# Routing and expert phases: bias products by whole rows, last rows on VectorE, bf16 tables, fills moved to the tail, and unread products ahead of the first gather

## What was changed

- The bias: 65 products with one column each (and the transposed b1) become one product that loads b1 and eight products of 512 columns that add ln_b through w1, six before the inverse of the order and two after it; four transposes and a copy bring the result to b1T. The rescaling of w1 by ln_g goes from the start of the expert phase to the end of the first routing phase.
- The rows: the last eight tiles of normalised rows go from ScalarE to VectorE. alpha is computed ahead of the ranks and stored behind each row as eight numbers, of which only its own expert's isn't zero (a row has 138 numbers, before 132); the operation of each pair that masked alpha goes.
- The tables at_hi and at_lo are laid out with the tile number innermost and made from bf16 operands; a table of numbers for it is filled by ScalarE in the setup.
- The fill of k_op goes from VectorE in the setup to GpSimd; the fills of mask_qk, o_sb and v_aug (fill_outputs, one of five fills for each step) go from the start to the last seven pairs of the first expert phase.
- In both expert phases eight products of 512 columns, whose result nobody reads, stand ahead of the first transpose, and the first pair's product comes after the second tile's transpose, before after the third's.

```diff
-ROW = D + 4
-ALPHA, SLOPE, SHIFT, EXPERT = D, D + 1, D + 2, D + 3
+ROW = D + 2 + E
+SLOPE, SHIFT, ALPHAS = D, D + 1, D + 2
@@ setup_phase, VectorE @@
-            for k_op in sh.k_op[0:2]:
-                nc.vector.memset(k_op[:], 1.0).then_inc(dve_fill, 1)
...
             link(nc.vector.tensor_copy(sh.cgbT[:, 0:3 * E], sh.bank[0][:, 0:3 * E]))
+            dve.wait_ge(sh.const_ready, 3)
+            one_of = sh.em8[:].rearrange("p (e o) -> p e o", o=1).to_broadcast([P, E, E])
+            other = sh.em8[:].rearrange("p (o e) -> p o e", o=1).to_broadcast([P, E, E])
+            link(nc.vector.tensor_tensor(sh.shift_of[:], one_of, other, ALU.is_equal))
+            link(nc.vector.tensor_tensor(sh.shift_of[:], sh.shift_of[:],
+                                         sh.cgbT[:, 2 * E:3 * E].rearrange("p (o e) -> p o e", o=1).to_broadcast([P, E, E]),
+                                         ALU.mult))
+        @blk.scalar
+        def _(act):
+            act.wait_ge(sh.const_ready, 2)
+            nc.scalar.activation(sh.number[:], sh.row128[:].rearrange("p (q o) -> p q o", o=1).to_broadcast([P, P, NT]),
+                                 ACT.Copy).then_inc(number_ready, 1)
+            act.wait_ge(number_ready, 1)
@@ route_phase, VectorE @@
-            link(nc.vector.tensor_reduce(sh.rows[:, :, EXPERT], cand[:], axis=AX.X, op=ALU.min))
-            nc.vector.tensor_tensor(onehot[:], cand[:], over_e(sh.rows[:, :, EXPERT]), ALU.is_equal) \
-              .then_inc(onehot_ready, 1)
+            link(nc.vector.tensor_reduce(cmin[:], cand[:], axis=AX.X, op=ALU.min))
+            nc.vector.tensor_tensor(onehot[:], cand[:], over_e(cmin[:]), ALU.is_equal).then_inc(onehot_ready, 1)
             dve.wait_ge(rstd_ready, NCHUNK)
             nc.vector.tensor_tensor(score[:], sh.mx[:], norm.rstd[:], ALU.mult).then_inc(score_ready, 1)
+            dve.wait_ge(exp_ready, 1)
+            link(nc.vector.tensor_scalar(ex[:], sh.exp_mx[:], 2.0, 2.0, ALU.mult, ALU.add))
+            link(nc.vector.reciprocal(alpha[:], ex[:]))
+            dve.wait_ge(onehot_ready, 1)
+            nc.vector.tensor_tensor(sh.rows[:, :, ALPHAS:ALPHAS + E], onehot[:], over_e(alpha[:]), ALU.mult) \
+              .then_inc(alpha_ready, 1)
             dve.wait_ge(rank_ready, 1)
...
...
-            for c in range(NCHUNK):
-                nc.vector.tensor_tensor(at_lo[:, chunk(c), :], sh.row128[:].rearrange("p (o n) -> p o n", o=1)
...
-                if c == 0:
-                    dve.wait_ge(exp_ready, 1)
-                    nc.vector.tensor_scalar(ex[:], sh.exp_mx[:], 2.0, 2.0, ALU.mult, ALU.add).then_inc(ex_ready, 1)
-                if c == 1:
-                    dve.wait_ge(ex_ready, 1)
-                    nc.vector.reciprocal(sh.rows[:, :, ALPHA], ex[:]).then_inc(alpha_ready, 1)
+            over_s = lambda x: x.rearrange("p (o t) -> p o t", o=1).to_broadcast([P, NT, NT])
+            nc.vector.tensor_tensor(at_hi[:, 0, :, :], sh.number[:, 0:NT, :], over_s(hi[:]), ALU.is_equal).then_inc(hi_ready, 1)
             dve.wait_ge(hi_ready, 1)
+            nc.vector.tensor_tensor(at_hi[:, 1, :, :], at_hi[:, 0, :, :], over_s(sh.tile_id[:]), ALU.mult).then_inc(hi_ready, 1)
+            for c in range(LO_PARTS):
+                at = slice(LT * c, LT * (c + 1))
+                nc.vector.tensor_tensor(at_lo[:, :, at], sh.number[:, :, at], lo[:, at].rearrange("p (o t) -> p o t", o=1)
+                                        .to_broadcast([P, P, LT]), ALU.is_equal).then_inc(lo_ready, 1)
+            dve.wait_ge(scale_ready, NCHUNK)
+            for t in range(CT * (NCHUNK - 1), NT):
+                ins = nc.vector.tensor_scalar(sh.rows[:, t, 0:D], sh.x[:, t, :], both[:, t:t + 1], norm.shift[:, t:t + 1],
+                                              ALU.mult, ALU.add)
+            ins.then_inc(last_rows, 1)
...
             if f:
...
+            else:
+                for i in range(E):
+                    dve.wait_ge(inner_done, i + 1)
+                    nc.vector.tensor_scalar(sh.w1[:, i, :], sh.w1[:, i, :], sh.cgbT[:, E + i:E + i + 1], None, ALU.mult) \
+                      .then_inc(sh.scaled, 1)
@@ route_phase, GpSimd @@
+            if f == 0:
+                for k_op in sh.k_op[0:2]:
+                    ins = nc.gpsimd.memset(k_op[:], 1.0)
+                link(ins)
             first_power(0)
@@ route_phase, ScalarE @@
             if f == 0:
                 rows(1)
-                act.wait_ge(b1_ps, 1)
-                nc.scalar.activation(sh.b1T[:].rearrange("p c e -> p e c"), ps_b1[:, 0:E * FC]
-                                     .rearrange("p (e c) -> p e c", c=FC), ACT.Copy).then_inc(b1_ready, 1)
-                act.wait_ge(b1_ready, 1)
             else:
                 rows(2)
             act.wait_ge(hi_ready, 1)
-            nc.scalar.activation(at_hi[:, :, 2, :], at_hi[:, :, 0, :], ACT.Copy, scale=sh.part_id[:]) \
+            nc.scalar.activation(at_hi[:, 2, :, :], at_hi[:, 0, :, :], ACT.Copy, scale=sh.part_id[:]) \
               .then_inc(hi_parts, 1)
             if f == 0:
                 rows(2)
-            rows(3)
+                act.wait_ge(inner_done, E)
+                nc.scalar.activation(bias_rows[:], ps_bias[0:E, :], ACT.Copy).then_inc(bias_ready, 1)
+                act.wait_ge(bias_ps, 1)
+                nc.scalar.activation(sh.b1T[:].rearrange("p c e -> p (c e)"), ps_biasT[:, 0:FC * E], ACT.Copy) \
+                  .then_inc(bias_ready, 1)
@@ route_phase, SyncE @@
             for c in range(NCHUNK):
                 sp.wait_ge(back_ready, 1)
-                sp.wait_ge(xn_ready, c + 1)
+                sp.wait_ge(*((last_rows, 1) if c == NCHUNK - 1 else (xn_ready, c + 1)))
@@ route_phase, TensorE @@
+            def shifted(experts):
+                for e in experts:
+                    nc.tensor.matmul(ps_bias[0:E, :], sh.shift_of[:, e, :], sh.w1[:, e, :], start=False,
+                                     stop=(e == E - 1)).then_inc(inner_done, 1)
+            EARLY = 6
             if f == 0:
                 pe.wait_ge(sh.inner_loads, 16 * INNER_LOADS)
-                nc.tensor.matmul(ps_b1[:, 0:E * FC], sh.b1rows[:], sh.ident[0:E * FC, 0:E * FC], start=True, stop=False)
-                for e in range(E):
-                    for c in range(FC):
-                        ins = nc.tensor.matmul(ps_b1[:, e * FC + c:e * FC + c + 1], sh.w1[:, e, c * P:(c + 1) * P],
-                                               sh.cgbT[:, 2 * E + e:2 * E + e + 1], start=False,
-                                               stop=(e == E - 1 and c == FC - 1))
-                ins.then_inc(b1_ps, 1)
+                nc.tensor.matmul(ps_bias[0:E, :], sh.ident[0:E, 0:E], sh.b1rows[:], start=True, stop=False)
+                shifted(range(EARLY))
...
-                ins = nc.tensor.matmul(invp[:, 0:2 * NT], at_lo[:, t, :],
-                                       at_hi[:, t, 1:3, :].rearrange("p a s -> p (a s)"),
+                ins = nc.tensor.matmul(invp[:, 0:2 * NT], at_lo[:, :, t],
+                                       at_hi[:, 1:3, :, t:t + 1].rearrange("p a s o -> p (a s o)"),
                                        start=(t == 0), stop=(t == NT - 1))
             ins.then_inc(inverse_ready, 1)
+            if f == 0:
+                shifted(range(EARLY, E))
+                pe.wait_ge(bias_ready, 1)
+                for c in range(FC):
+                    ins = nc.tensor.transpose(ps_biasT[:, c * E:(c + 1) * E], bias_rows[:, c * P:(c + 1) * P],
+                                              sh.ident[0:E, 0:E])
+                ins.then_inc(bias_ps, 1)
@@ expert_phase, ScalarE @@
-            if f == 0:
-                nc.scalar.activation(sh.mask_qk[0:P // 2, :, :], sh.before[0:P // 2, :].rearrange("p (o q) -> p o q", o=1)
...
-                fill_outputs(nc, serial(act, Steps(act_step)), sh)
-            for i in range(3):
-                transposed(i)
-            for p in range(2):
-                low_hidden(p)
+            transposed(0)
+            transposed(1)
+            low_hidden(0)
+            transposed(2)
+            low_hidden(1)
...
+                if f == 0 and p >= NT:
+                    fill_step(p - NT)
@@ expert_phase, VectorE @@
+            flat = xg.rearrange("p t c -> p (t c)")
...
             if f == 0:
-                dve.wait_ge(sh.inner_loads, 16 * INNER_LOADS)
-                for i in range(E):
-                    nc.vector.tensor_scalar(sh.w1[:, i, :], sh.w1[:, i, :], sh.cgbT[:, E + i:E + i + 1], None, ALU.mult) \
-                      .then_inc(scaled, 1)
...
+                alpha = flat[:, bass.ds(e[p] * (ROW + 1) + (NT - 1 - p) * ROW + ALPHAS, 1)]
                 dve.wait_ge(half_ready, last_tile(p) + 1)
-                nc.vector.tensor_scalar(masked_alpha[p % 2][:], row[:, EXPERT:EXPERT + 1], sh.pair_mark[:, p:p + 1],
-                                        row[:, ALPHA:ALPHA + 1], ALU.is_equal, ALU.mult).then_inc(alpha_masked, 1)
...
```

(108 more changed lines are left out.)

6 lines of the change are left out of this document (removed).

## The program it belongs to

```python
x = x + 0.5 * ffn(layernorm(x));  x = x + attention(layernorm(x));  x = x + 0.5 * ffn(layernorm(x))
def ffn(x):                                   # 8 experts, each 128 -> 512 -> 128
    eid = argmax(x @ centroids.T)             # one expert for each token
    alpha = sigmoid(sum(x * centroids[eid]))
    xln = xn * ln_g[eid] + ln_b[eid]          # xn: x normalised
    return x + alpha * (relu(xln @ w1[eid] + b1[eid]) @ w2[eid] + b2[eid])
```

## The kernel as it stood

| stretch, us | what | PE | DVE | ACT | POOL | clock |
|---|---|---|---|---|---|---|
| 0 to 11 | setup, first tiles | 3.28 | 8.12 | 2.75 | 3.20 | 1.00 |
| 11 to 22 | routing 1, affinities | 8.19 | 9.14 | 8.17 | 10.26 | 1.00 |
| 22 to 47.3 | routing 1, order and stores | 16.36 | 12.26 | 10.71 | 11.30 | 0.51 |
| 47.3 to 55.2 | expert phase 1, up to its first product | 1.40 | 6.87 | 5.03 | 5.61 | 0.50 |
| 80 to 142 | expert phase 1, most of its pairs | 56.89 | 37.39 | 27.23 | 35.68 | 1.00 |
| 700 to 762 | expert phase 2, most of its pairs | 52.80 | 35.59 | 24.84 | 34.93 | 0.98 |

### One profiled run, no edit

One profiled execution on the slowest core, in us unless ns is written; L12 is line 12 of the kernel. 1 busy time (PEld: TensorE's weight loads), 2 busy tenths in 40 slices (PEclk: granted clock), 3 DMA queues, 4 the chain that ended last, 5 costly groups with the idle time before them and its releaser, 6 DMA issues. The chain is left out here.

```text
span 762.3 us, 18811 instructions
## 1 busy us (share of the span) xinstructions
PE 653.1 (86%) x5879; PEld 384.7 (50%) x5879; DVE 572.7 (75%) x1374; ACT 482.1 (63%) x888; POOL 334.9 (44%) x535
## 2 busy tenths in 40 slices
PE   5729999467399999999999999999999876189996
PEld 3729888345133444344443444444443254079885
DVE  7745656376498999999999999999999118546555
ACT  4456553079108778887788778787788846346541
POOL 5737764359512332324232342323322217577744
PEclk9559999879558999999999999999999998589999
DMA  8536544226501111111011100111010000366541
GB/s 266 172 118 204 179 158 143 71 91 195 188 14 47 33 33 30 47 46 33 24 39 47 46 24 26 46 46 41 25 30 4 2 1 2 133 191 182 176 141 62
DMA packets 42532, 63.98 MB, mean 84 GB/s; under 512 B 8939, under 2 KB 20451, under 8 KB 42438
## 3 DMA queue, kind: packets, MB, share of 16 engines
q1 hardware_dynamic: 38342, 54.26, 21.8%
q0 software_dynamic: 4096, 8.53, 4.4%
HBM read 27.03 MB, written 15.22 MB: 55 GB/s over the span
## 5 line engine op out<-in xcount | busy, mean ns | idle before, releaser
L1190 DVE TENSOR_REDUCE block_max<-psum 128x4 f32<-128x512 f32 x576 | 360.2, 684 | 17.3 <-PE psum L1241 7.4
L1149 ACT ACTIVATE a_probs<-psum 128x1024 f32<-128x1024 f32 (+1 forms) x320 | 285.3, 940 | 50.9 <-PE psum L1271 46.0
L1241 PE MATMUL psum<-k_op,q_op 64*128 64x128 bf16 (+2 forms) x1280 | 179.3, 272 | 15.2 <-PEq L744 12.2
L1106 POOL TENSOR_SCALAR_AFFINE_SELECT a_probs<-a_probs 128x512 f32<-128x512 f32 x128 | 80.1, 636 | 247.3 <-ACT a_probs L1149 247.2
L1241 PEld LDWEIGHTS psum<-k_op,q_op 64*128 64x128 bf16 x1280 | 81.0, 96 | 155.1 <-DVE block_max L1190 126.0
L1296 PE MATMUL psum<-a_probs,v_aug 128*32 128x512 f32 (+3 forms) x1536 | 156.5, 500 | 2.3 <-ACT a_probs L1149 1.1
L1271 PE MATMUL psum<-q_op,k_op 64*128 64x512 bf16 (+3 forms) x768 | 131.7, 331 | 3.4 <-ACT a_probs L1149 2.0
L619 ACT ACTIVATE e_hT<-psum,b1T 128x128 f32<-128x128 f32 x156 | 48.7, 363 | 83.5 <-PE psum L707 82.7
L707 PE MATMUL psum<-y_sb,e_w 128*128 (+1 forms) x624 | 91.5, 293 | 8.0 <-DVE e_hT L651 3.1
L651 DVE TENSOR_SCALAR e_hT<-psum,b1T 128x128 f32<-128x128 f32 x156 | 47.5, 346 | 63.3 <-PE psum L707 51.4
L707 PEld LDWEIGHTS psum<-y_sb,e_w 128*128 128x128 f32 x624 | 79.0, 199 | 19.3 <-issue 16.8
(11 more groups left out here) (150 smaller groups left out, 701.4 us busy)
## 6 DMA issues: line engine op xcount, KB each, us to landing
e_w<-w_sb SPq DMA_DIRECT2D x78, 256.0 KB, 2.7
row_dram<-att_sb SPq DMA_DIRECT2D x8, 528.0 KB, 3.4
q_dram<-q_parts SPq DMA_DIRECT2D x8, 384.0 KB, 2.9
k_dram<-q_parts SPq DMA_DIRECT2D x8, 384.0 KB, 3.5
q_op<-q_dram SPq DMA_DIRECT2D x32, 96.0 KB
k_op<-k_dram SPq DMA_DIRECT2D x96, 32.0 KB
q_op<-q_dram SPq DMA_DIRECT2D x96, 32.0 KB
k_op<-k_dram SPq DMA_DIRECT2D x32, 96.0 KB
```

What stands on the lines that cost most here:

```text
L1106: nc.gpsimd.affine_select(out=block, in_=block, compare_op=ALU.is_ge, fill=0.0, base=0, pattern=[[0, 2], [0, 2], [1, P]], channel_multipli ...
L1149: nc.scalar.activation(probs[u % 2][:, pair, :, cols], scores[pair].rearrange("p (h q) -> p h q", q=QW)[:, :, cols], ACT.Exp, scale=SCALE) ...
L1190: nc.vector.tensor_reduce(places(ring[i][1]), ring_bank[i % NBANK].rearrange("p (a q) -> p a q", q=P), axis=AX.X, op=ALU.max).then_inc(rin ...
L1241: ins = nc.tensor.matmul(bank[:, col:col + width * P], q_op[g][rows, h // 2, t * P:(t + 1) * P], k_op[g][rows, h // 2, j * P:(j + width) * ...
```

## Expected

It took chains, not an engine's total, to bound the kernel: stored rows end routing phases, then expert phases run at TensorE's pace. Gains of 5.5 + 2.5 + 3 + 2, or 13 us, gave 750.5 us, between 745.5 and 757.

## Timing with the edit

The edit saved 2.7% of the run time.

The kernel after takes 742.75 us (median of 4 runs, 740.96 to 745.33) against 763.49 us: a ratio of 0.9725, 95% interval 0.9689 to 0.976, or 20.7 us less. The prediction was 750.5 us, between 745.5 and 757. The profiled execution took 745.33 us, its span is 743.6 us; against the span before that is 18.7 us, and the table says where they were gained. Each row gives the start of one event in the two traces.

A forecast was written before the change was run, and what follows sets the result against it.

The forecast's parts named there:

- the operation removed from each pair gives nothing: Expert phases' pairs: dropping VectorE's operation that masked alpha was to gain nothing, since VectorE isn't the limit there.
- the expert phase runs at TensorE's pace: Both expert phases: each begins with a gather, then runs at TensorE's pace, so the first product's gain stays to the end.
- The bias products, predicted at 5.5 us: First routing phase: products out of ScalarE's way and rows split, first gather at about 42.5 us, not 48.06: about 5.5 us.
- The second routing phase, predicted at 2.5 us: Second routing phase: GpSimd's last numbers sooner beside shorter bf16 tables, but last rows queue on VectorE behind them: 2.5 us.
- The order of the first pair, the early scaling of w1 and the unread products: Start of both expert phases: first product sooner by 2 and 1 us, unread products about 1 us in each phase.
- The unread products, predicted at 1 us in each phase: Start of both expert phases: first products run at half clock; unread products may give back about 1 us in each.
- The rival: In 78 pairs alpha's computed address delays VectorE 0.25 us, TensorE waits: 19.5 us more, 770 us; chance of slower 0.04.
- the last term: Expert phases' pairs: the operation removed from each pair, counted as no gain.

## Afterwards

### Why the prediction was wrong

**The main cause.** The gain of 20.7 us has two large parts. One is the operation that VectorE no longer does in each pair: taken out of the kernel before alone, it gained 11.2 us. The other is ScalarE's wait for the bias products: put behind the last rows in the kernel before, nothing else changed, it gained 7.0 us. Both at once in the kernel before gave 745.8 us beside 742.75 us for the whole change; what is left of it is worth about 3 us by these two medians, or 1.6 us by the ratios 0.9746 and 0.9725 of 764 us, and their intervals overlap. That rest is a difference: in the profiled executions the kernel after is some 6 us shorter outside the expert phases' pairs than the kernel with the two edits, and its pairs are 6.5 us longer (77.20 and 76.85 us, against 73.41 and 74.11 us).

**The step that failed: "the operation removed from each pair gives nothing, since VectorE isn't the limit there".** The direction of the total was right, and this step made it too small. It stands beside the prediction's premise that the expert phase runs at TensorE's pace, and it names no row; VectorE's busy time in the table before, 37.39 of 62 us, looks like slack. But a pair's work on VectorE is a loop: the hidden operation (bias and relu of half of the first product, 0.61 us), the masking (0.26 us), the sum with b2 (0.28 us), a wait for it (0.24 us), the update of the rows (0.35 us), beside which the queue loads the expert's number, and 0.48 us in which the queue works out addresses from it. By the starts in the trace this loop, whose operations overlap in part, took 2.05 us in the kernel before; TensorE took 1.97 us a pair while nothing held it. VectorE therefore fell behind by 0.08 us a pair; when the two buffers for the first product were used up, TensorE had to wait for it, and the pairs from there to the last few ran at about 2.3 us, because in most of them the load took 0.5 to 0.6 us and not 0.30 us and outlasted the update.

Without the operation the loop takes 1.98 us (not 1.8: the masking overlaps its neighbours, and the wait for the sum grows from 0.24 to 0.34 us). A gain of 0.07 us in the loop is small; what pays is that the slow pace begins 11 pairs later in the first expert phase and 8 in the second (single slips of 0.3 us, as from 73.27 to 75.60 us in the kernel after, took part in bringing it on; their cause was not tried). In the profiled executions that is 7.89 us of 18.7. An operation of the same form put back into the kernel after cost 12.9 us; and with VectorE's load of the expert number, and the register work behind it, moved into the wait for the sum the pairs keep 1.97 us to the end and the kernel takes 732.18 us. That VectorE's loop sets the pace is shown so from both sides. Why the load takes 0.30 us in the early pairs and 0.57 us in the later ones was not tried.

The Trainium skill's page "Perfetto Trace Analysis", section "Per-engine timelines", says that the reported time of an instruction of VectorE runs from its start in the ALUs to the acknowledged write, so that the wait for a semaphore and the spreading of its update lie outside. The trace agrees: the update starts 0.34 us after the end of the sum it waits for, and this time, some 0.15 us of the queue's register work included, is in no busy share.

**The bias products, predicted at 5.5 us for the first routing phase.** The mechanism was right, ScalarE's late rows held the stores. The phase gained 7.39 us. With the wait alone moved the gather came 5.47 us earlier, which is the size predicted. More came from GpSimd's last numbers, for which the first store waits and which the prediction counted in the second phase only: they ended at 31.20 us and not at 34.24 us, and the first store went out at 31.29 us, before at 34.32 us. The setup ended 1.07 us earlier, but at GpSimd's last shift only 0.21 us of that was left (28.34 us, before 28.55 us). From the first store to the gather it took 9.38 us and not the 8.3 us of the second routing phase before: the stores had landed at 38.20 us, but the phase now ends with the bias, whose last copy runs from 39.23 to 39.43 us.

**The second routing phase, predicted at 2.5 us.** 3.37 us were gained: the kernel after is 11.74 us ahead at the score behind attention and 15.11 us ahead at the first gather. The stores start 4.75 us earlier after that score, since GpSimd's last numbers no longer run beside the tables (five operations in 1.6 us, before 6.4 us); 1.38 us go back, because the last rows on VectorE end at 645.27 us, 5.7 us after the first store was issued. The tables did get shorter, at_hi from 1.23 to 0.69 us for 1024 elements. The Trainium skill's page "VectorE: DVE Perf Modes", section "What auto-detection actually checks", gives as a condition for the doubled rate that every tensor is 16-bit with step ±1. The traces agree: with bf16 beside f32 the same 1024 elements took 1.23 us.

**The order of the first pair, the early scaling of w1 and the unread products, predicted at 5 us together.** From first gather to first second product only 0.51 us and 0.23 us were gained. With one tile fewer ahead of it and w1 scaled earlier the first product did come sooner after the gather, by 1.09 and 1.14 us where 2 and 1 us were predicted. But 0.58 and 0.91 us of it went back before the first second product, ahead of which the first products of three pairs stand: in phase 1 all three ran at half clock (2.05, 1.92 and 1.82 us; before, the third took 1.47 us), in phase 2 the second took 2.07 us and the third 1.61 us (before, the third took 1.06 us). The unread products, predicted at 1 us in each phase, gave nothing: without them the kernel took 741.78 us, against 742.75 us. The clock was higher with them while TensorE waited (0.91 of full speed in phase 1, without them 0.61), and it fell before most of the products that count.

**The rival, an address of alpha that delays TensorE by 0.25 us in each pair,** did not come at that size: in the fast pairs the loop with the address took 1.98 us, and the loop of the kernel before without mask and without address 1.97 us. That the address costs nothing isn't shown. With an operation put back beside it the loop took 2.11 us, 0.06 us more than the kernel before with its mask. And the kernel before with mask and bias wait gone, which has no such address, had 1 slow pair in its profiled execution, the kernel after 20 (but with the mask alone gone, also without the address, there were 14). No run took the address alone out of the kernel after, so why its pairs are slower than those of the two edits stays open.

**The sum.** Predicted 5.5 + 2.5 + 5 + 0 = 13 us; in the profiled executions 7.39 + 3.37 + 0.74 + 7.89, less 0.67 us between the end of the first expert phase's pairs and the score behind attention, is 18.7 us. Against the 0 of the last term stand the 7.89 us of the pairs; the routing phases were 2.8 us better than predicted and the 5 us came to 0.74 us, so that two more terms were off and in part made up for each other by luck.

### What to carry to other kernels

Whether an engine is the limit of a pipelined loop is read from the distance between the starts of one of its instructions, queue work and waits included, and not from its busy share: here a VectorE that was 60% busy held the pairs at 2.05 us and later at about 2.3 us, beside 1.97 us of TensorE. Where two engines' loops differ by a few per cent, the buffers hide it for some iterations (12 pairs here, 23 after the change); look at the last ones, since that is where a small saving buys more than its own length. A row that names who ended a wait is checked against that one's own end: the product that the operation needed in a slow pair had ended 2.5 us before. Unread work that kept TensorE's clock up bought nothing here, because waits stood between it and the products that should profit.

### What the runs showed of the hardware

VectorE's load of a register from SBUF takes 0.30 us on its queue in the fast pairs and 0.57 us in the slow ones of the kernel after, while SyncE's takes 0.27 us throughout. It overlaps with the instruction issued ahead of it: beside the update of 0.35 us the load of 0.30 us costs nothing, and of 0.57 us the part beyond the update's end is paid. Issued behind the sum it took 0.56 us in the fast pairs too, where the wait for the sum hides it. In the kernel after 23 of the 24 loads of over 0.40 us ran while another engine's queue loaded from the same table; in the kernel before 15 of 30 loads that ran alone were as long, so the reason is open.

GpSimd's first three operations on 128x32 numbers for the rows took 1.1 to 1.4 us each beside VectorE's table operations (both routing phases before) and 0.24 to 0.38 us each when those stood elsewhere (both after).

The table products read at_lo and at_hi with a step of 32 elements now: 32 of them took 4.17 us in the first routing phase at the full clock and 4.15 us in the second at a granted clock of 0.50; before, they took 1.86 us in the first at 0.50. Which of the two operands costs it was not tried. In the second phase it lay on no path that sets the end, since the last store lands later, at 648.05 us. In the first it did: the products run from 30.79 to 34.96 us, the last two bias products stand behind them on TensorE until 38.11 us, and the bias ends the phase.
